# Eight-dim heads: the turned maxima of the next step move from behind the sixteen value products to in front of them

## What was changed

In the loop's turn b, `turn_max(b + 1)` is issued ahead of `values(b - 1)` instead of behind it. `values` takes a list of its four units now, and is given all four.

```diff
-                def values(b):
-
-                    if b % GB == 0:
+                def values(b, units):
+
+                    if b % GB == 0 and units[0] == 0:
                         pe.wait_ge(h8.v, G0 + b // GB + 1)
-                    for u in range(4):
+                    for u in units:
                         for j in range(HG):
...
-                    ins.then_inc(h8.o, 1)
+                    if units[-1] == 3:
+                        ins.then_inc(h8.o, 1)
...
                     if b < B:
                         shifted(b, (2, 3))
-                    if 1 <= b <= B:
-                        values(b - 1)
                     if b + 1 < B:
                         turn_max(b + 1)
+                    if 1 <= b <= B:
+                        values(b - 1, (0, 1, 2, 3))
                     if b % GB == 2 and g < NG - 1:
```

## What the kernel has to compute

```python
# L0 and L3: 16 heads, 8 dimensions a head
q = split_heads(x @ Wq + bq); k = split_heads(y @ Wk + bk); v = split_heads(y @ Wv + bv)
scores = einsum('bhqd,bhkd->bhqk', q, k) / sqrt(8)
weights = softmax(scores, axis=-1)
out = einsum('bhqk,bhkd->bhqd', weights, v)
out = out.transpose(0, 2, 1, 3).reshape(B, SQ, 128) @ Wo + bo
x = x + tanh(g_xattn) * out
```

## The kernel as it stood

| | before |
|---|---|
| median of 3 runs | 796.48 us (789.18 to 797.4) |
| profiled execution: its time | 798.17 us |
| profiled execution: its span | 796.1 us |
| TensorE matmul busy | 668.2 us (84% of the span) |
| VectorE busy | 453.5 us (57%) |
| ScalarE busy | 395.7 us (50%) |
| GpSimd busy | 311.3 us (39%) |
| eight-dim stage, run 0 (34 to 125 us) | TensorE busy 83.53 of 91.00 us, granted clock 0.98 |
| eight-dim stage, run 1 (651 to 745 us) | TensorE busy 80.60 of 94.00 us, granted clock 0.96 |

### Profiler output for the unedited kernel

The page is one execution under the profiler, slowest core; times in us unless marked ns, Lnnn a source line. Parts: engine busy times, 40 slices in busy tenths (PEclk is TensorE's granted clock), DMA queues, the critical chain, the costliest instruction groups (busy, mean ns, idle before and its releaser), DMA issues.

```text
span 796.1 us, 17394 instructions
## 1 busy us (share of the span) xinstructions
PE 668.2 (84%) x6461; PEld 561.5 (71%) x6461; DVE 453.5 (57%) x1407; ACT 395.7 (50%) x969; POOL 311.3 (39%) x266
## 2 busy tenths in 40 slices
PE   3698994489999797999999999795699967997885
PEld 2487783379899786888886854564489856776774
DVE  4366868523234568475666767655533346778752
ACT  3466541146555465365555567321155846665641
POOL 4555532726052256122232337401324457454131
PEclk9999998589999899799999999985599989999977
DMA  5543651766863201000000020002447643620001
GB/s 146 146 117 92 195 179 57 235 188 188 250 185 113 73 21 27 1 1 2 1 2 0 2 80 1 1 1 69 134 138 228 178 134 91 159 68 2 3 13 40
DMA packets 60716, 70.92 MB, mean 89 GB/s; under 512 B 7051, under 2 KB 40859, under 8 KB 60635
## 3 DMA queue, kind: packets, MB, share of 16 engines
q1 hardware_dynamic: 57563, 63.52, 28.4%
q0 software_dynamic: 3072, 6.30, 2.6%
HBM read 48.89 MB, written 20.91 MB: 88 GB/s over the span
## 4 chain that ended last, share of the span: by engine, by line
PE 65%; DVE 15%; POOL 5%; ACT 5%; DMA 4%; issue 4%; SPq 0%; POOLq 0%; ACTq 0%; DVEq 0%
PE banks L1435 8%; PE banks L1451 7%; PE banks L1550 5%; PE banks L1252 4%; PE banks L1559 4%; PE banks L1570 4%; PE banks L1164 3%; PE banks L1275 3%; PE banks L1122 3%; PE banks L1264 3%; PE banks L1123 3%; PE banks L1124 3%; PE banks L1603 2%; DMA xsb<-xs 2%; PE banks L1230 2%
## 5 line engine op out<-in xcount | busy, mean ns | idle before, releaser
L961 ACT ACTIVATE hT<-banks,wup 128x128 f32<-128x128 f32 x304 | 86.5, 369 | 72.0 <-PE banks L1435 71.1
L892 ACT ACTIVATE pT<-banks 77x512 f32<-77x512 f32 x128 | 69.0, 589 | 49.2 <-PE banks L1252 48.6
L605 POOL TENSOR_TENSOR kbd<-k,const 96x1248 fp32r<-96x1248 f32 x32 | 72.7, 2284 | 36.2 <-PE banks L1252 33.7
L700 POOL DMA_INDIRECT xs<-xn,slot x48 | 46.9, 977 | 101.1 <-DVE ysb L2205 50.4
L1435 PE MATMUL banks<-xTs,wup 128*128 128x128 f32 x608 | 83.6, 283 | 2.0 <-ACT hT L961 1.2
L660 POOL TENSOR_TENSOR sh<-sh,rd 128x616 f32<-128x616 f32 x32 | 38.9, 1217 | 115.0 <-DVE rd L1850 115.0
L1451 PE MATMUL banks<-wd,hT 128*128 x608 | 80.4, 276 | 0.1
L1435 PEld LDWEIGHTS banks<-xTs,wup 128*128 128x128 f32 x608 | 77.4, 200 | 2.7 <-issue 2.4
L1451 PEld LDWEIGHTS banks<-wd,hT 128*128 128x128 f32 x608 | 73.7, 192 | 0.4 <-issue 0.3
L2205 DVE COPY ysb<-banks 128x128 f32<-128x128 f32 x76 | 22.1, 291 | 90.3 <-PE banks L1451 89.1
L585 POOL TENSOR_TENSOR rstd<-vv,const 128x4 f32<-128x4 f32 x24 | 25.4, 1059 | 111.2 <-DVE vv L1801 110.9
(11 more groups left out here) (322 smaller groups left out, 1595.8 us busy)
## 6 DMA issues: line engine op xcount, KB each, us to landing
wup<-in_up SPq DMA_DIRECT2D x76, 258.0 KB, 3.4
q<-queries SPq DMA_DIRECT2D x21, 256.0 KB, 4.2
queries<-qc SPq DMA_DIRECT2D x8, 512.0 KB
wd<-in_down SPq DMA_DIRECT2D x8, 512.0 KB, 6.1
ys<-ysb SPq DMA_DIRECT2D x16, 256.0 KB
k<-keys SPq DMA_DIRECT2D x24, 156.0 KB, 3.7
xs<-zt SPq DMA_DIRECT2D x2, 1472.0 KB, 10.6
keys<-kc SPq DMA_DIRECT2D x8, 312.0 KB, 4.3
```

Source lines behind the costliest of these rows:

```text
L605: pool.tensor_tensor(kbd[b % NB8][0:96, :, :, :].bitcast(F32R), kb, m, ALU.mult).then_inc(h8.kbd, 1)
L700: pool.indirect_dma_start(xs[hh], bass.IndirectOffsetOnAxis(ap=idx[hh % 2][k_][:, t:t + 1], axis=0), xn8[hh % 2][:, t, :], None).then_inc( ...
L892: act.activation(pT[b % 2][0:SK, u, :], ps[0:SK, 2 + u % 2, :], ACT.Exp, scale=D8 ** -0.5)\
L961: ins = act.activation(hT[T % 3][:, c, :], ps[:, T % 2, c * P:c * P + P], func, bias=wup[T % NW][:, HID + c:HID + c + 1])
```

## Expected

TensorE's own list was taken to set the pace (busy 164.13 of 185.00 us in the two eight-dim stages). Losses of 4.9 and 1.6 us, less about 2.5 us, gave +4 us: 800.5 us, range 795 to 806 us.

## Measured

The kernel now needs 0.89% more time.

| | before | after |
|---|---|---|
| median of 20 runs each | 795.48 us (789.18 to 798.36) | 802.62 us (797.84 to 807.94) |
| ratio | | 1.0089, 95% interval 1.007 to 1.0109 |
| profiled execution: time, span | 798.17, 796.1 us | 802.73, 800.6 us |

The change costs 7.1 us (0.0089 x 795.48; interval 5.6 to 8.7 us).

What follows compares the result with a forecast made beforehand.

Steps and rivals of the forecast that it cites:

- main mechanism: TensorE at the turn moved ahead of the values: stands still about 0.36 us for the second maxima, plus 0.05 us signal.
- A plain step: Eight-dim stages: 0.39 us wait for ScalarE's copy won, 0.41 us lost before the values; same or up to 0.1 us gained.
- Of the 28 moved turns, only 12 have nothing to win.: Turns with values or a front of the next group behind them: shifted scores already follow without a wait.
- The exposed wait: TensorE's wait for the second maxima, signal included: 0.41 us in each of 12 steps with nothing won, 4.9 us.
- Some 4 routing steps: Where TensorE already waits for maxima, values ending 0.4 us later delay VectorE's division, and this is passed on: 1.6 us.
- Steps with side work on VectorE: Steps where VectorE's side work makes TensorE wait afterwards absorb part of the loss; with plain steps, about 2.5 us back.
- On the other side: Second maxima ready early in most steps: new wait mostly vanishes, 16 plain steps keep 0.39 us; 6 us less, about 790.5.

Runs made afterwards that it cites:

- run 0: Not a follow-up kernel: the part of every kernel's execution whose loop steps b include those with VectorE's routing work of the experts; no separate time given.
- run 1: Not a follow-up kernel: another part of every kernel's execution, with its own loop steps b; its stage is given as 651 to 758 us.

## Review

### Why the forecast held, and which of its terms were off

The forecast was 800.5 us, 4 us slower, within 795 to 806 us; the median is 802.62 us and the loss 7.1 us. The direction and the main mechanism held. The size did not come from its sum as written: two terms were too small, what was to be set against them was too large, and one kind of step was counted among the even ones though it loses.

The main cause: with the turn of the maxima in front of the sixteen value products, TensorE waits at it for VectorE's second maxima (11.5 us in all instead of 2.1, 0.34 to 0.35 us in every moved step), a wait that the value products used to cover. It was shown by shortening those maxima from 0.80 to 0.32 us: the wait is gone and either order takes the same time, 791.97 and 791.99 us. That run also takes work from VectorE; but in a step where the new order wins nothing, one with the next group's values behind the turn, the growth fell with the wait from 0.56 to 0.08 us.

- *A plain step stays the same or gains up to 0.1 us.* It held where the wait to be won is there: 4.98 us after 4.99. Both sides of the exchange were larger than reckoned: 0.59 us lost, 0.54 us won, where the forecast had 0.41 and 0.39.
- *Of the 28 moved turns, only 12 have nothing to win.* This count was too low. In the trace of before, ScalarE's copy of the turned maxima makes the shifted scores wait 0.39 us or more in 10 of the 16 others, and 0.17 us in one. Where TensorE has other work of some length behind the turn, the copy is done in time already: with eight routing products there, step b = 13 of run 0 grew from 6.15 to 6.76 us, like a step of the 12.
- *The exposed wait costs 0.41 us a step, and 12 steps win nothing for it: 4.9 us.* With the new order in those 12 steps alone the kernel took 5.3 us more (2.8 to 7.7; 3.0 by the medians alone), so the sum fits within a wide interval. The size of one step does not, and that the sum comes out near is in part luck: where no routing work came in, a step with the next group's values behind the turn grew by 0.56 to 0.58 us, one with the next front by 0.38 to 0.39 us in run 0, and two of those in run 1 shrank. This is the first mis-sized term: the forecast counted the wait alone, as if the turn itself took no more of TensorE's time in its new place. In its old place the scores followed it after 0.08 us; in its new place the values follow it after 0.26 us. The new order moved a wait of 0.34 us and a join of 0.26 us into the line, and took out the 0.08 us of the turn's old place; that makes 0.52 us, and the 0.07 us that are missing to 0.59 lie ahead of the wait, as the values used to start 0.07 us before the modelled end of the shifted scores.
- *Some 4 routing steps pass the late division on: 1.6 us.* These are steps of run 0 in which VectorE has routing work of the experts behind its division. This is the second mis-sized term. With the new order in 5 such steps alone the kernel took 3.1 us more (1.0 to 5.3). In its trace b = 5, 9 and 10 of run 0 grew by 0.67 to 0.69 us each, and b = 14 and 15 together by 0.66; b = 13, with 0.61 us, belongs to the exposed wait instead. The forecast counted a step only where TensorE already waited for the maxima; but a step with 0.06 us to spare (maxima done at 87.58 us, their bank needed at 87.64) is as good as one that waits.
- *Steps with side work on VectorE absorb part of it, and plain steps give a little back: 2.5 us.* Less came. In run 1 the steps b = 7 and b = 11 are 0.16 and 0.20 us shorter than before (6.23 after 6.39, 5.41 after 5.61), behind steps that grew by 0.56 and 0.57; with the new order in the 12 steps alone b = 3 is shorter by 0.17 (6.65 after 6.82). VectorE's work holds the projection there, and TensorE's wait for it shrank from 0.86 to 0.30 us in one of them. The plain steps gave nothing that stayed: in run 1, b = 14 fell from 4.98 to 4.64 us and b = 15 behind it rose from 3.07 to 3.40.
- *On the other side, second maxima that are ready early would make the kernel 6 us faster.* The short maxima made that case: a plain step then fell from 4.99 to 4.54 us, but the whole kernel was no faster than with the old order. Steps behind routing work still grew (b = 9 of run 0 from 4.99 to 5.18 us), since the values still ended later, and 16 plain steps were too many to count on. The median granted clock of the ten runs was also lower with the new order, 0.911 against 0.915. Where the gain of the plain steps went in full was not shown.

That the 12 steps hold the whole loss, as one reading of the trace after had it, was wrong: with the new order in the 16 others alone the kernel still took 5.1 us more (3.2 to 7.0). What stays open is how exactly the loss divides between the exposed wait and the late division; the 12 steps and the 16 were measured at 5.3 and 5.1 us and together at 7.1.

### What to carry to other kernels

On an engine that works in order, ask of each independent piece of work which wait it covers where it stands, before moving something past it: here the value products covered 0.35 us of the maxima in every step, and in front of them the turn laid it bare in 28 steps to win a wait of about the same size that only 10 of them had. Then follow the moved work's consumers: the values ended up to 0.7 us later, and where VectorE had 0.06 us to spare this became a wait on the engine that the change meant to relieve. Count steps by their slack, not by the waits that show already.

### What was not expected of the hardware

A lone turn joins badly to products with 32 columns. The values start 0.07 us ahead of the modelled end of what stands before them, whether that is a row of eight shifted scores (ending at 88.02 + 0.71 = 88.73 us in the kernel before, values at 88.66) or the turn (ending at 91.23 + 0.33 = 91.56 in the changed one, values at 91.49). So 0.26 of the turn's 0.33 us stand in TensorE's line there; with scores behind it, it was 0.08 us (89.67 to 89.75). The page of the Trainium skill "TensorEngine Tiling (Array Packing)", section Key Properties, says that changing the tiling mode drains TensorE. The trace agrees, if these products run as column tiles: 0.26 us from turn to values, against 0.08 us from turn to scores.

TensorE's granted clock fell to its lower level for about 3 us at different places in the two traces. Windows of the changed kernel (length, busy us and instructions by engine, granted clock, DMA share, GB/s):

```profile
680.00:683.00 3.00, 1.94 (x17) 1.48 (x21) 2.17 (x5) 2.31 (x6) 2.92 (x4) 1.00 0.00 0
683.00:686.00 3.00, 3.00 (x38) 2.62 (x39) 1.15 (x2) 1.04 (x3) 2.11 (x1) 0.51 0.81 228
```

Windows of the kernel before, around the same step of run 1.

```profile
674.00:677.00 3.00, 1.90 (x28) 1.64 (x32) 2.55 (x5) 1.93 (x5) 2.92 (x3) 1.00 0.00 0
677.00:680.00 3.00, 3.00 (x67) 2.52 (x59) 2.01 (x4) 2.67 (x6) 2.50 (x2) 1.00 0.68 203
```

At 0.51 of 2.4 GHz the level is that of 1.2 GHz; the step that holds it (run 1, b = 3) took 8.24 us instead of 6.82. In the kernel before, TensorE had been busy about as little ahead of the same step (1.90 of 3.00 us, against 1.94), and kept its clock. In run 0 both traces have such a fall, at different steps (0.68 from 103 to 106 us before, 0.58 from 68 to 72 us after). Over run 1's stage (651 to 758 us) the changed kernel has a clock of 0.92 against 0.97, but the old order has 0.94 there too in the trace with short maxima, and over the whole span the two clocks are 0.918 and 0.917. Over the 20 runs of the changed kernel the median clock is 0.916, over 29 runs of the kernel before 0.915. So the falls do not explain the difference, and steps that hold one were left out of the comparison of steps.
